# A four-layer graph network on one core: the second layer's mask moved to GpSimd, its maxima in fours, lower rows by one selector product

## The edit

- The second layer's mask is no longer added to the scores by TensorE. `scores` ends with the product that subtracts the maximum, ScalarE takes the exponential, and a new GpSimd operation (`cut1`) multiplies it by the transposed adjacency, 512 in all (16 graphs, 2 groups, 4 tiles, 4 heads). `weigh` waits for `probs1` in place of the eviction. `edge_tiles` and its sixteen loads are gone.
- The maxima go four heads at a time in place of two.
- The lower rows: the three bfloat16 parts of all heads of a group lie side by side as columns of `f_cols`; four products with the identity turn them into rows (`parts_to_rows`), which ScalarE moves to `f_rows`, and each head's row is spread by one product of 512 columns with a selector column of `sel_b`. There are three groups a graph: layer 0, the four heads, and the output head.
- `exp_p` is a buffer of layer 0's own (it shared `exp_a` before), `exp_b` has seven slots in place of six, and the four lists in `TURNS` are new.

```diff
-AT_ONCE = {"mx": 2, "st": 4}
+AT_ONCE = {"mx": 4, "st": 4}
...
 TURNS = {
...
-        edge_tiles = sb("edge_tiles", [P, HG, T, N], BF16)
...
+        exp_p = sb("exp_p", [P, T + 1, N])
...
-        SLOTS = T + 2
+        SLOTS = T + 3
...
-        f_parts = [sb(f"f_part{i}", [P, GATS, T], BF16) for i in range(3)]
+        f_cols = [sb(f"f_cols{i}", [P, T, P], BF16) for i in range(2)]
+        f_rows = [sb(f"f_rows{i}", [P, N], BF16) for i in range(2)]
+        sel_f = sb("sel_f", [P, H3])
+        sel_b = sb("sel_b", [P, H3], BF16)
...
+            def cut1(b, g, t, hh):
+                pool.wait_ge(*after(b, moved(("st", g, t, hh))))
+                pool.tensor_tensor(exp1(g, t, hh).bitcast(I32), exp1(g, t, hh).bitcast(I32), edge_t[:, t, :], ALU.mult)\
+                    .then_inc(sig.raised("probs1", (g, t, hh)), 1)
...
+            def parts_to_rows(b, i):
+                first = (0, 1, 1 + H3)[i]
+                key, s = ("fr", i), stream_and_slope(first)[0]
+                for count in highest(b, *free(b, key), sig.value("f_part_" + s, (first, 2))):
+                    pe.wait_ge(*count)
+                for t in range(T):
+                    last = pe.matmul(bank(key)[:, t * P:(t + 1) * P], f_cols[min(i, 1)][:, t, :], ident_b[:], start=True, stop=True)
+                last.then_inc(filled(key), 1)
+
             def spread_below(b, idx):
...
-                spread(bank(key), [part[:, idx, :] for part in f_parts]).then_inc(filled(key), 1)
+                pe.matmul(bank(key)[:], sel_b[:, h:h + 1].to_broadcast([P, P]), f_rows[min(i, 1)][:], start=True, stop=True)\
+                  .then_inc(filled(key), 1)
...
-                        pe.matmul(bank(key)[:], first_row_r[at, :], max_rows[at, g, :], start=False, stop=False)
-                    for c in range(HG):
-                        for hh in heads:
-                            at, keys, key = slice(hh * D1, (hh + 1) * D1), slice(c * D1, (c + 1) * D1), ("st", g, t, hh)
-                            last = pe.matmul(bank(key)[keys, :], ident_b[at, at], edge_tiles[at, c, t, :], start=False, stop=True)
-                            if c == HG - 1:
-                                last.then_inc(filled(key), 1)
+                        pe.matmul(bank(key)[:], first_row_r[at, :], max_rows[at, g, :], start=False, stop=True)\
+                          .then_inc(filled(key), 1)
...
-                        pe.wait_ge(*after(b, moved(("st", g, t, hh))))
+                        pe.wait_ge(*after(b, sig.value("probs1", (g, t, hh))))
...
+                drain(b, ("fr", 0), f_rows[0][:])
...
+                        drain(b, ("fr", group_of(1 + h)), f_rows[1][:], needed=[product_of(("below", H3))] if h else [])
...
+            def dots_done():
+                if len(taken) > waited[0]:
+                    dve.wait_ge(dots, len(taken))
+                    waited[0] = len(taken)
```

More of the change, by code:

```diff
@@ L189, in gat_mix_program @@
         ident_in, first_row = o_t[:, 0, 0:P], o_t[:, 1, 0:P]
-        edge_bias_t = xb[:].rearrange("p t f -> p (t f)").bitcast(BF16).rearrange("p (t n) -> p t n", n=N)
         given = {"wq": h_sb[:, 0:2, :], "wk": h_sb[:, 2:4, :], "wv": below_b[:].rearrange("p (k n) -> p k n", n=F),
@@ L208, in fills_of, with group_of @@
             return T if h == 0 else 2 if h < H3 else 0
+        def group_of(idx):
+            return 0 if idx == 0 else 1 if idx <= H3 else 2
         def columns_of(h):
@@ L214, in gat_mix_program @@
         phases = {
-            "pre": [("h0", 0), ("h0", 1), "g0", "fb0"] + [("ab0", j) for j in range(T)],
+            "pre": [("h0", 0), ("h0", 1), "g0", ("fr", 0), ("bl", 0), "fb0"] + [("ab0", j) for j in range(T)],
             "mid": [("a0", 0), ("a0", 1), "stats0", "norm0", "x1", ("q", 0), "v"],
@@ L229, in gat_mix_program @@
         for h in range(H3 + 1):
-            phases["back"] += [("wh", h, j) for j in range(fills_of(h))] + [("g3", h), ("fb", h)]
+            phases["back"] += [("wh", h, j) for j in range(fills_of(h))] + [("g3", h)]
+            phases["back"] += [("fr", group_of(1 + h))] if h in (0, H3) else []
+            phases["back"] += [("bl", 1 + h), ("fb", h)]
             phases["back"] += [("ab", h, j) for j in range(T)]
@@ L248, in gat_mix_program @@
         merged = {engine: in_turns(turns) for engine, turns in TURNS.items()}
-        fills = {("pre", "g0"): [("g", 0)], ("pre", "fb0"): [("below", 0), ("top", 0)], ("mid", "v"): ["v0", "v1"]}
+        fills = {("pre", "g0"): [("g", 0)], ("pre", "fb0"): [("top", 0)], ("mid", "v"): ["v0", "v1"]}
+        for i in range(3):
+            fills["back" if i else "pre", ("fr", i)] = [("fr", i)]
+        for idx in range(GATS):
+            fills["back" if idx else "pre", ("bl", idx)] = [("below", idx)]
         for n in (1, 2):
@@ L271, in gat_mix_program @@
                 fills["back", ("wh", h, j)] = [(f"wh{j}", h)]
-            fills["back", ("g3", h)] = [("g", 1 + h), ("below", 1 + h)]
+            fills["back", ("g3", h)] = [("g", 1 + h)]
             fills["back", ("fb", h)] = [("top", 1 + h)]
@@ L359, in high_exp @@
         def high_exp(idx, j):
-            return exp_a[:, j, :] if idx == 0 else exp_b[:, ((idx - 1) * T + j) % SLOTS, :]
+            return exp_p[:, j, :] if idx == 0 else exp_b[:, ((idx - 1) * T + j) % SLOTS, :]
         def below_row(idx):
-            return exp_a[:, T, :] if idx == 0 else below_b[:]
+            return exp_p[:, T, :] if idx == 0 else below_b[:]
         def exp1(g, t, hh):
@@ L379, in gat_mix_program @@
         xt_loaded = new_semaphore("xt_loaded")
-        edge_tiled = new_semaphore("edge_tiled")
         stored = new_semaphore("stored")
@@ L387, in gat_mix_program @@
         bv_through = new_semaphore("bv_through")
-        READY = 12
-        CONSTANTS = ["w0", "ident_r", "ident_b", "edge_bias", "edge_bias_t", "first_row_r", "bo", "wq", "wk", "wv", "w2", "adj_t_r", "degree", "wo3", "wh", "wa"]
+        READY = 14
+        CONSTANTS = ["w0", "ident_r", "ident_b", "sel_f", "sel_b", "edge_bias", "first_row_r", "bo", "wq", "wk", "wv", "w2", "adj_t_r", "degree", "wo3", "wh", "wa"]
         n_loads = {s: 0 for s in loaded}
@@ L444, in _ @@
                 load_row("back", n, src)
-            sp.wait_ge(constants, made("edge_bias_t"))
-            for hh in range(HG):
-                for c in range(HG):
-                    sp.dma_start(edge_tiles[hh * D1:(hh + 1) * D1, c], edge_bias_t[c * D1:(c + 1) * D1])\
-                      .then_inc(edge_tiled, 16)
             def begin(i):
@@ L491, in _ @@
                 pool.memset(vals_b[:, i, :, 0:1], 1.0).then_inc(ready, 1)
+            for i in range(2):
+                pool.memset(f_cols[i][:], 0.0).then_inc(ready, 1)
             pool.wait_ge(ready, READY)
@@ L531, in mid_stream @@
                 add_row(b, "bo", xa, xa, 1)
+                for g in range(G1):
+                    for t in range(T):
+                        for p in parts["st"]:
+                            yield "st", g, t, p
+                            for hh in heads_of("st", p):
+                                cut1(b, g, t, hh)
                 yield "stats1"
@@ L636, in spread_g @@
                 spread(bank(key), [g_r[:, idx, :]]).then_inc(filled(key), 1)
+            def parts_to_rows(b, i):
[3 more added lines that the diff above has]
+                    pe.wait_ge(*count)
+                for t in range(T):
+                    last = pe.matmul(bank(key)[:, t * P:(t + 1) * P], f_cols[min(i, 1)][:, t, :], ident_b[:], start=True, stop=True)
+                last.then_inc(filled(key), 1)
             def spread_below(b, idx):
-                s, key = stream_and_slope(idx)[0], ("below", idx)
-                for count in highest(b, *free(b, key), sig.value("f_part_" + s, (min(idx, 1) if idx <= H3 else idx, 2))):
+                key, i = ("below", idx), group_of(idx)
+                h = idx - 1 if i == 1 else 0
+                for count in highest(b, *free(b, key), moved(("fr", i))):
                     pe.wait_ge(*count)
-                spread(bank(key), [part[:, idx, :] for part in f_parts]).then_inc(filled(key), 1)
+                pe.matmul(bank(key)[:], sel_b[:, h:h + 1].to_broadcast([P, P]), f_rows[min(i, 1)][:], start=True, stop=True)\
+                  .then_inc(filled(key), 1)
             def spread_top(b, idx):
@@ L702, in pre_stream @@
                 spread_g(b, 0)
+                yield "fr", 0
+                parts_to_rows(b, 0)
+                yield "bl", 0
+                spread_below(b, 0)
                 yield "fb0"
-                spread_below(b, 0)
                 spread_top(b, 0)
@@ L768, in mid_stream @@
                 yield "mr", 0
-                if b == 0:
-                    pe.wait_ge(edge_tiled, 16 * HG * HG)
                 max_to_rows(b, 0)
@@ L833, in back_stream @@
                     spread_g(b, 1 + h)
+                    if h in (0, H3):
+                        yield "fr", group_of(1 + h)
```

(37 more changed lines are left out.)

## The computation

```python
# layer 0: one GAT head, slope 0.2; layer 3: four GAT heads and an output head, slope 0.01
e = f1[:, :, :, None] + f2[:, :, None, :]
e = jnp.where(e > 0, e, LEAKY_ALPHA * e)
e = jnp.where(adj[None, None] > 0, e, NEG_INF)
attn = jax.nn.softmax(e, axis=-1)
out = jnp.einsum('bhnm,bhmo->bhno', attn, Wh)

# layer 1: masked attention, 8 heads of 32
scores = jnp.einsum('bhqd,bhkd->bhqk', q, k) * scale
scores = jnp.where((adj == 0)[None, None, :, :], -jnp.inf, scores)
attn = jax.nn.softmax(scores, axis=-1)
out = jnp.einsum('bhqk,bhkd->bhqd', attn, v)
```

## Where the time went without the edit

| | |
|---|---|
| time, median of 3 | 2781.2 us |
| profiled execution: its time, its span | 2779.69 us, 2777.9 us |
| mean granted TensorE clock | 0.953 of full speed |
| TensorE products (PE) busy | 2465.8 us, 89% |
| weight loads (PEld) | 1852.9 us, 67% |
| VectorE (DVE) | 2018.4 us, 73% |
| ScalarE (ACT) | 1068.8 us, 38% |
| GpSimd (POOL) | 768.0 us, 28% |
| chain that ended last | PE 62%, DVE 20%, issue 6%, POOL 6%, ACT 2% |

### Profiler output for the unedited kernel

How to read it: one execution, slowest core, us unless ns; L and a number is a source line. 1 busy time by engine, 2 the same in 40 slices (tenths; PEclk the granted TensorE clock), 3 DMA queues, 4 the chain that set the end, 5 groups by cost and what they waited for, 6 DMA issues and landing times.

```text
span 2777.9 us, 48989 instructions
## 1 busy us (share of the span) xinstructions
PE 2465.8 (89%) x18308; PEld 1852.9 (67%) x18308; DVE 2018.4 (73%) x5474; ACT 1068.8 (38%) x2017; POOL 768.0 (28%) x640
## 2 busy tenths in 40 slices
PE   5789899898989989899898989989898998989876
PEld 3376767667676766767677676766767677666764
DVE  4776776868778687776868777686877868777563
ACT  1234343343524334353443524334352433434331
POOL 1031413224132231413223132332413223141231
PEclk9789999999999999999999999999999999999988
DMA  6000000000000000000000000000000000000000
GB/s 176 9 8 9 8 17 8 16 2 16 9 8 16 8 9 9 16 9 9 16 1 16 9 8 17 8 9 9 16 9 8 16 1 16 2 16 2 1 9 8
DMA packets 30632, 38.92 MB, mean 14 GB/s; under 512 B 2624, under 2 KB 24000, under 8 KB 30400
## 3 DMA queue, kind: packets, MB, share of 16 engines
q1 hardware_dynamic: 30400, 35.79, 4.2%
HBM read 25.30 MB, written 8.39 MB: 12 GB/s over the span
## 4 chain that ended last, share of the span: by engine, by line
PE 62%; DVE 20%; issue 6%; POOL 6%; ACT 2%; DVEq 0%; POOLq 0%
PE bank L658 19%; PE bank L854 8%; PE bank L602 8%; PE bank L745 4%; PE bank L751 4%; PE bank L726 3%; PE bank L596 3%; POOL exp_b L519 3%; PE bank L676 3%; DVE picked L1153 2%; DVE h_sb L1124 2%; PE bank L628 2%; PE bank L789 2%; DVE exp_b L1171 2%; DVE xb L1124 2%
## 5 line engine op out<-in xcount | busy, mean ns | idle before, releaser
L519 POOL TENSOR_TENSOR exp_b<-exp_b,edge_t 128x512 int32<-128x512 int32 x320 | 404.7, 1290 | 1137.1 <-ACT exp_b L911 1137.1
L658 PE MATMUL bank<-vals_b,exp_b 128*128 128x257 f32 x2560 | 618.5, 390 | 17.6 <-POOL exp_b L519 17.5
L658 PEld LDWEIGHTS bank<-vals_b,exp_b 128*128 128x128 f32 x2560 | 474.0, 192 | 126.5 <-issue 35.7
L1184 DVE CUSTOM_DVE_ANT_0 bank<-bank,edge_bias 128x512 f32<-128x512 f32 x512 | 340.8, 719 | 63.5 <-PE bank L676 63.5
L1001 ACT ACTIVATE h_sb<-bank,rden_g_b 128x256 f32<-128x256 f32 x320 | 151.6, 474 | 527.9 <-DVE rden_g_b L1347 525.9
L945 ACT ACTIVATE exp_a<-bank 128x512 f32<-128x512 f32 x512 | 264.3, 603 | 179.5 <-PE bank L734 179.5
L911 ACT ACTIVATE exp_b<-exp_b,vals_b 128x512 f32<-128x512 f32 x320 | 218.2, 727 | 131.3 <-DVE exp_b L1171 131.3
L1153 DVE CUSTOM_DVE_ANT_0 picked<-bank,edge_bias 128x512 bf16<-128x512 f32 x384 | 242.0, 686 | 15.2 <-PE bank L628 11.1
L854 PE MATMUL bank<-wo_sb,ht_all 128*128 128x260 f32 x1024 | 230.7, 384 | 10.1 <-ACT ht_all L892 10.1
L1171 DVE SCALAR_TENSOR_TENSOR exp_b<-below_b,vals_b,bank 128x512 f32<-128x512 f32 x320 | 221.5, 742 | 16.8 <-PE bank L628 16.8
L1339 DVE TENSOR_SCALAR h_sb<-h_sb 128x256 f32<-128x256 f32 x320 | 99.7, 312 | 173.1 <-ACT h_sb L1001 173.1
(11 more groups left out here) (174 smaller groups left out, 4557.6 us busy)
## 6 DMA issues: line engine op xcount, KB each, us to landing
x_t<-in_x_t SPq DMA_DIRECT2D x16, 512.0 KB, 3.7
xa<-in_x SPq DMA_DIRECT2D x16, 512.0 KB, 3.9
out<-h_sb SPq DMA_DIRECT2D x16, 512.0 KB, 2.9
edge_tiles<-xb SPq DMA_DIRECT2D x16, 128.0 KB, 5.7
exp_b<-in_adj SPq DMA_DIRECT2D x1, 1024.0 KB, 7.9
edge_t<-in_adj_t SPq DMA_DIRECT2D x1, 1024.0 KB, 10.1
wo_sb<-in_L_gnn_W_out SPq DMA_DIRECT2D x1, 1024.0 KB, 8.0
ht_all<-in_L_gnn_W_heads SPq DMA_DIRECT2D x8, 128.0 KB, 4.9
```

The costliest lines, as they stand in the source:

```text
L519: pool.tensor_tensor(high_exp(idx, j).bitcast(I32), high_exp(idx, j).bitcast(I32), edge_t[:, j, :], ALU.mult)\
L658: last = pe.matmul(bank(key)[:, i * width:(i + 1) * width], high_exp(idx, c)[:, t * P:(t + 1) * P], vals[:, c, 0:width], start=c == 0, sto ...
L1184: dve.tensor_tensor_reduce(bank(key)[:], bank(key)[:], edge_bias[:, t, :], 1.0, START_MAX, ALU.add, ALU.max, max_c[:, g, t, hh:hh + 1]).th ...
```

## On the chip

Run time went up by 6.4%.

The changed kernel takes 2960.2 us (2957.22 to 2962.06, four runs) beside 2780.36 us before: a ratio of 1.0644, 95% interval 1.0626 to 1.0663. It is 180 us slower, where 90 us less were forecast.

A forecast was written before the change was run, and what follows sets the result against it. The prediction took TensorE to bound the kernel, busy 368.05 of 400 us in the steady part. Savings of 56.5, 82 and 43 us made 181 us; half counted as gained gave 2690 us, range 2610 to 2790.

The forecast's parts named there:

- GpSimd has room: GpSimd's queue: 512 masks add 668 us, bringing it from 768 to about 1436 us, still about half of the span.
- the strongest way to the other side: Last layer's weighing and head products wait for GpSimd's queue: 1.7 us per group, 218 us, about 2820 us; slower 0.19.
- VectorE loses nearly nothing: VectorE keeps nearly all its work and, at three quarters busy, holds part of the gain.
- The bias products: Second layer's mask on TensorE: 2048 products leave, 56.5 us, and with them up to 47.7 us of idle time.
- The lower rows: 1152 products at 85.8 us become 96 products, at most 29 us, and 192 transposes, 14 us: 43 us less.
- The maxima: 512 score products for the maxima, four at a time at 0.086 us each: from 125.7 to 44 us, 82 us less.
- Half of the gain would be lost: Over the whole kernel, half of the 181 us of TensorE time was counted as gained.
- the 181 us: TensorE time to be saved by bias products, maxima and lower rows together, without the idle time.

## Review

### Why the prediction was wrong

**The main cause, outright.** The change is 180 us slower because its new orders cost 151 us, four times what the relief of TensorE gives, and the full masks on GpSimd cost 68 us on top. In three steps: relieving TensorE, with the old orders and the masks cut to one column, takes 37 us off (2741.7 beside 2778.8 us). The new orders, with the same small masks, put 151 us on (2892.7 us). Widening the masks to 512 columns puts another 68 us on (2960.2 us). With the old orders the full masks cost 240 us (2981.6 us), so the new orders do hide most of the masks, at nearly the price of what they hide. What is left of the masks under the new orders comes mostly through VectorE, as far as the waits in the traces tell: TensorE's spreading products wait 64.5 us for `top_f` in place of 25.0 us, while the weighing and the third layer's head products wait 6.8 us in all for GpSimd.

**The new orders were given no term: the first step that failed.** The forecast spoke of work removed and added and left the four rewritten lists out of its sum, at nothing and without a reason. They are the largest term, 151 us. At the turn from one graph to the next TensorE waits for VectorE, busy 7.2, 7.0 and 5.9 of 10 us, after which the granted clock falls as low as 0.50 and reads below 0.95 for 60 us. With small masks the old orders have a like stretch, but the clock is low for about half as long: 37 of 200 pieces of 10 us read below 0.95, and 74 with the new orders. The first head's products take 441 ns where the old orders have 298, and the query products 717 where they have 456; the same 15396 products keep TensorE busy about 145 us longer (an estimate: 171 us by the records, less 26 us for 65 products without one). What keeps the clock down longer was not tested apart.

**"GpSimd has room", by its share of the span, was the second step that failed.** Half of the span (48%) is right as a mean. But the masks of a graph come in one stretch, among the third layer's masks, and in an in-order queue; with the old orders GpSimd was busy through whole pieces of 10 us there, and the full masks cost 240 us. That the weighing would wait, as the strongest way to the other side had it, is half right: its time of 2820 us was too low, and the wait is not the weighing's own. With the old orders, full GpSimd work that nobody waits for took 2975.4 us beside 2981.6 us, and the waits appeared before the third layer's head products in its place.

**"VectorE loses nearly nothing" was wrong by 136 us.** Its busy time went from 2018.4 to 2154.5 us, and back to 2017.6 with masks of one column. Small operations with two SBUF inputs last about as long as a mask beside them: the one that writes `top_f` went from 175 to 736 ns in the mean, and the spreading products wait for it. With the new orders that wait is 39.5 us longer with full masks than with masks of one column, more than half of the 68 us.

**The sizes of the relief.** The bias products went, as counted (56.5 us). The lower rows cost 61.6 us (39.7 for the selector products and 21.9 for the transposes, in the run with small masks), where 43 were forecast and 85.8 stood before. The maxima were to fall from 125.7 to 44 us at the price of the score products in fours; they rose to 155.0 us, because each needs a bank and VectorE empties one in 0.65 us. The price itself did not fit: of the 1536 score products three go into one bank, 0.26 us a bank, and each maxima product fills a bank of its own, 0.245 us already in pairs. Other products stand between the groups of the score products, too; with the old orders, which part most of the maxima like that, the maxima in fours cost 99.3 us. The Trainium skill (TensorEngine Tiling (Array Packing), "Gotcha 1: PSUM Pressure") warns that row tiling raises the pressure on PSUM, as each row tile writes another bank; here the banks' reader set the pace. Four heads or two made no difference to the time: 2960.5 us with pairs under the new orders, 3 us between the two under the old.

**Half of the gain would be lost** was a guess. With the old orders and small masks 37 of the 181 us reached the end, but the maxima were in pairs there and gave nothing. What TensorE was relieved of in that run is an estimated 82 us: 56.5 us of bias products and 26 us of the lower rows (85.8 us less 21.3 us for the transposes and 38 us for 96 selector products at 0.40 us). So the share of a half was near, by luck; the sizes and the missing term were not.

### What to carry to other kernels

Read the room on an engine from the stretch where the new work falls and from its queue there, not from its share of the span: with the old orders GpSimd was busy 47% of the span and without a gap where the masks fell. When a change comes with a new order, cross the two (old order with new work, new order with the new work made small) before either is credited or blamed. Products that run side by side gain only while whoever empties their banks keeps up; give them other work in between. A price per product carries over only between products that fill as many banks.

### What the runs showed of the hardware

- A VectorE operation on four elements a partition, with two SBUF inputs, takes 0.16 to 0.17 us, and 1.19 to 1.30 us while GpSimd multiplies 128x512 int32 tiles at 1.29 us. With the second layer's masks cut to one column (196 ns) the three operations shown are back at 162 to 166 ns in the mean.
- The same 15396 products at nearly the same idle time (332 and about 324 us) took 2558 and about 2413 us of TensorE's time, at mean granted clocks of 0.885 and 0.945 (the second of each pair with the estimated 26 us of products without a record). The order of the work, and not only the sum of the waits, went with what TensorE's products cost.
